# Reordering the first group of a fused layer, and turning w_down's signs by DMA transposes

**Profiler page.** How to read it: one execution, slowest core, us unless ns; L and a number is a source line. 1 busy time by engine, 2 the same in 40 slices (tenths; PEclk the granted TensorE clock), 3 DMA queues, 4 the chain that set the end, 5 groups by cost and what they waited for, 6 DMA issues and landing times.

```text
span 1623.0 us, 52917 instructions
## 1 busy us (share of the span) xinstructions
PE 1597.7 (98%) x23076; PEld 797.3 (49%) x23076; DVE 1050.4 (65%) x1746; ACT 715.4 (44%) x881; POOL 346.9 (21%) x286
## 2 busy tenths in 40 slices
PE   6998999999999999999999999999999999999999
PEld 3554554545445454554545545454554445545454
DVE  7865775757667475775757667475775757667473
ACT  4373634526354351634526354352634526354351
POOL 2022121221312122121221312122121221312120
PEclk9999999999999999999999999999999999999999
DMA  8001001010110101001010110102001010110100
GB/s 331 28 2 53 28 17 39 28 54 28 46 36 2 54 28 54 28 16 40 28 54 28 42 40 2 53 28 54 28 15 41 28 54 28 40 41 3 53 2 27
DMA packets 85699, 65.02 MB, mean 40 GB/s; under 512 B 64880, under 2 KB 64880, under 8 KB 84976
## 3 DMA queue, kind: packets, MB, share of 16 engines
q1 hardware_dynamic: 85488, 61.62, 12.4%
HBM read 29.10 MB, written 16.78 MB: 28 GB/s over the span
## 4 chain that ended last, share of the span: by engine, by line
PE 92%; ACT 0%; DVE 0%; issue 0%
PE proj L338 29%; PE ud L393 28%; PE ud L354 26%; PE ov L377 4%; PE sc L366 4%; PE ud L403 0%; ACT wdT L893 0%; DVE region L718 0%
## 5 line engine op out<-in xcount | busy, mean ns | idle before, releaser
L338 PE MATMUL proj<-wq,xT 128*128 128x512 f16 x2160 | 496.1, 379 | 0.5 <-issue 0.2
L354 PE MATMUL ud<-xT,wuT 128*128 128x512 f16 x2048 | 475.6, 381 | 3.8 <-issue 3.7
L393 PE MATMUL ud<-wdT,region 128*128 128x512 f16 x2048 | 454.2, 380 | 4.3 <-ACT wdT L893 4.3
L338 PEld LDWEIGHTS proj<-wq,xT 128*128 128x128 f16 x2160 | 207.0, 98 | 248.2 <-issue 5.0
L393 PEld LDWEIGHTS ud<-wdT,region 128*128 128x128 f16 x2048 | 198.3, 98 | 237.8 <-ACT wdT L893 4.5
L354 PEld LDWEIGHTS ud<-xT,wuT 128*128 128x128 f16 x2048 | 196.9, 98 | 237.7 <-issue 7.5
L1070 POOL TENSOR_TENSOR region<-region 128x512 f32<-128x512 f32 x105 | 150.1, 1430 | 764.1 <-DVE region L683 764.1
L930 ACT ACTIVATE region<-ud 128x512 f32<-128x512 f32 x240 | 143.3, 597 | 321.3 <-PE ud L354 320.6
L676 DVE SCALAR_TENSOR_TENSOR region<-region 128x1024 f16<-128x1024 f32 x120 | 147.0, 1225 | 178.5 <-ACT region L945 178.5
L718 DVE SCALAR_TENSOR_TENSOR region<-ud,hn,region 128x512 f32<-128x512 f32 x64 | 48.0, 751 | 216.6 <-PE ud L393 216.0
L614 DVE SCALAR_TENSOR_TENSOR region<-proj,ln,bias 128x512 f32<-128x512 f32 x180 | 132.9, 738 | 85.2 <-PE proj L338 85.2
(11 more groups left out here) (141 smaller groups left out, 1206.8 us busy)
## 6 DMA issues: line engine op xcount, KB each, us to landing
out_dram<-region SPq DMA_DIRECT2D x64, 256.0 KB, 2.2
x_next<-in_L_attn_x_dram SPq DMA_DIRECT2D x15, 1024.0 KB, 5.5
region<-in_L_ffn_w_up_dram SPq DMA_DIRECT2D x4, 1024.0 KB, 14.7
region<-in_L_ffn_w_down_dram SPq DMA_DIRECT2D x4, 1024.0 KB, 14.9
region<-in_L_attn_W_qkv_dram SPq DMA_DIRECT2D x3, 1024.0 KB, 11.2
x_next<-in_L_attn_x_dram SPq DMA_DIRECT2D x4, 256.0 KB, 3.5
xT<-xs SPq DMA_TRANSPOSE x60, 2.8
bias<-in_L_attn_b_qkv_dram SPq DMA_DIRECT2D x1, 768.0 KB, 9.1
```

Of the source, the lines that this page charges most:

```text
L338: last = pe.matmul(proj[n % 2][:], xT[:, part, c, i * P:(i + 1) * P], wq16[:, wpart, c, col * C:(col + 1) * C], start=(k == 0), stop=(k == ...
L354: last = pe.matmul(ud[f % 2][:], wuT[:, c, f * P:(f + 1) * P], xT[:, part, c, :], start=(c == 0 and part == 0), stop=(c == CC - 1 and part ...
L393: last = pe.matmul(ud[i % 2][:], hT[:, part, f, i * P:(i + 1) * P], wdT[:, f, :], start=(f == 0 and part == 0), stop=(f == FC - 1 and part ...
```

**Starting point.**

| what | value |
|---|---|
| median of 3 runs | 1625.2 us (1622.39 to 1625.98) |
| the profiled execution: time, span | 1626.44 us, 1623.0 us |
| TensorE (PE) products busy | 1597.7 us, 98% |
| VectorE (DVE) busy | 1050.4 us, 65% |
| ScalarE (ACT) busy | 715.4 us, 44% |
| GpSimd (POOL) busy | 346.9 us, 21% |

**Reference program.**

```python
def _ternary_linear(x, w):
    alpha = jnp.mean(jnp.abs(w))
    w_t = jnp.sign(w) * (jnp.abs(w) > 0.5 * alpha).astype(w.dtype)
    w_q = w + jax.lax.stop_gradient(w_t - w)
    rms = jnp.sqrt(jnp.sum(x * x, axis=-1, keepdims=True)) / jnp.sqrt(jnp.asarray(d, x.dtype))
    return jnp.einsum('bsd,fd->bsf', x / (rms + EPS), w_q)
# attention of one token: 16 heads of 32
qkv = x @ W_qkv + b_qkv                  # 512 -> 3 x 512
k = jax.nn.softmax(k, axis=-1)
attn = jnp.einsum('bnhd,bngd->bnhg', q * SCALE, k)
out = jnp.einsum('bnhg,bngd->bnhd', attn, v)
# feed-forward: w_up is 2048 x 512, w_down 512 x 2048
h = jax.nn.gelu(_ternary_linear(x, w_up), approximate=False)
ffn = _ternary_linear(h, w_down)
# the whole, with xn the layernorm of x
x = x + attention(xn) + ffn(xn)
```

**Change tried.** Group 0 gets another order on all engines. The first load of w_qkv is issued behind the first tile of x. TensorE runs 48 products of the identity with itself first. The sums of w_up are taken on ScalarE ahead of the casts of x and of the sums of w_down. w_up's masks are turned two banks at a time between projections and early up products. The sums over partitions go to the ud banks, and the turns use the tp banks alone. w_down's signs are made as one float16 array, (w > t) - (w < -t), by two operations of VectorE for each quarter, and four DMA transposes write them to wdT.

```diff
 # sync
+            sp.dma_start(x_next[:, 0], x_groups[0][:, 0]).then_inc(x0_in[0], 16)
+            load_w(0, 1)
+            for i in range(1, TILES):
+                sp.dma_start(x_next[:, i], x_groups[0][:, i]).then_inc(x0_in[i], 16)
...
+            def turn_down():
+                sp.wait_ge(wt_turned, 16)
+                for c in range(CC):
+                    sp.wait_ge(dn_ready, c + 1)
+                    sp.dma_start_transpose(wdT[:, :, c * P:(c + 1) * P], pre["dn"][:, c]).then_inc(wdT_in[c], 16)
...
                     sp.dma_start(x_next[:], x_groups[s + 1]).then_inc(x_loaded, 16)
+                    if isinstance(s, int) and s == 0:
+                        turn_down()
 # tensor, first_group
+                for n in range(48):
+                    pe.matmul(flat["sc"][:, 0:P], ident[:], ident[:], start=True, stop=True)
                 turn_x(0)
                 project_first(0, 0, 1)
+                project_first(0, 1, 0)
                 for i in range(1, TILES):
                     turn_x(i)
...
+                project_first(2, 0, 1)
+                turn_weights(0, 1)
+                scores(0, 1)
+                project_first(2, 1, 0)
+                weight_sums(1)
+                turn_weights(2, 3)
+                weigh(0, 1)
+                project_first(2, 2, 2)
...
-                turn_weights(2)
-                scores(0, 3)
...
-                pe.wait_ge(wt_out, 12)
+                pe.wait_ge(pre_thr, 4)
+                turned = {1: (10, 11), 2: (12, 13), 3: (14, 15)}
                 for f in range(FC):
-                    if f == 4:
-                        turn_weights(3)
-                    if f == 12:
-                        pe.wait_ge(wt_out, 16)
+                    if f % 4 == 0:
+                        pe.wait_ge(wt_out, f + 4)
                     up(0, f)
+                    if f == 0:
+                        scores(0, 3)
+                    if f in turned:
+                        turn_weights(*turned[f])
                     if f == 1:
                         weigh(0, 3)
-                    if f in (7, 9, 12, 15):
-                        turn_weights({7: 4, 9: 5, 12: 6, 15: 7}[f])
-                pe.wait_ge(wt_out, 32)
+                for c in range(CC):
+                    pe.wait_ge(wdT_in[c], 16)
                 down_phase(0)
 # vector
+            def signs_down(c):
+                w, signs = pre["wdn"][:, c], pre["dn"][:, c]
+                dve.wait_ge(wt_turned, 4 * c + 4)
+                dve.tensor_scalar(signs, w, nthr[:, 1:2], None, ALU.is_lt).then_inc(dn_step, 1)
+                dve.wait_ge(dn_step, c + 1)
+                dve.scalar_tensor_tensor(out=signs, in0=w, scalar=thr[:, 1:2], in1=signs,
+                                         op0=ALU.is_gt, op1=ALU.subtract).then_inc(dn_ready, 1)
 # scalar, first_group
-                for p in range(8):
-                    gelu(0, 2 * p)
-                    gelu(0, 2 * p + 1)
-                    h_hi(0, p)
-                    square(0, p)
-                    if p in (1, 3, 4, 6):
-                        weights_out({1: 3, 3: 4, 4: 5, 6: 6}[p])
-                weights_out(7)
+                for f in range(FC):
+                    gelu(0, f)
+                    if f == 1:
+                        weights_out(*turned[f])
+                    if f % 2:
+                        h_hi(0, f // 2)
+                        square(0, f // 2)
+                    if f in turned and f > 1:
+                        weights_out(*turned[f])
```

More of the change, by code:

```diff
@@ L125, in layer_kernel @@
         up_pos_at = CC * 3 * C + 2 * FC * C
-        pre.update(carve(region[:, up_pos_at:], {"dn": ((2, 2, FF), F16)}))
+        pre.update(carve(region[:, up_pos_at:], {"dn": ((CC, FF), F16)}))
         pre["up_neg"] = wdT
@@ L158, in layer_kernel @@
         x_banks = [flat[n] for n in ("tp0", "tp1", "ud0", "ud1")]
-        w_bank_names = [("tp0", "ud0", "ud1")[n % 3] if n < 12 else ("tp0", "tp1", "sc", "ov")[n % 4] for n in range(32)]
-        sum_bank = flat["tp1"]
+        xf0 = [xf[:, 0], xf[:, 1]] + [xs[:, n].rearrange("p a c -> p (a c)").bitcast(F32) for n in range(2)]
+        w_bank_names = [("tp0", "tp1")[n % 2] for n in range(16)]
+        sum_banks = [ud[0][:, 0:4], ud[1][:, 0:4]]
         w_max, up_sums, dn_sums = parts[:, 0:3], parts[:, 5:9], parts[:, 9:13]
@@ L185, in layer_kernel @@
         wq_hi_ready, wq_lo_ready = sem("wq_hi_ready"), sem("wq_lo_ready")
-        masks_ready = sem("masks_ready")
+        masks_ready, dn_ready, dn_step = sem("masks_ready"), sem("dn_ready"), sem("dn_step")
+        wdT_in = [sem(f"wdT_in{c}") for c in range(CC)]
         wt_turned = sem("wt_turned")
@@ L223, in _, with load_w @@
         def _(sp):
-            for i in range(TILES):
-                sp.dma_start(x_next[:, i], x_groups[0][:, i]).then_inc(x0_in[i], 16)
             w_rows = w_qkv.rearrange("(c p) n -> p c n", p=P)
             b_rows = b_qkv.rearrange("(a n) -> a n", a=1).partition_broadcast(P)
-            for m, col in enumerate((1, 0, 2)):
+            def load_w(m, col):
                 sp.dma_start(pre["wqkv"][:, :, col * C:(col + 1) * C],
                              w_rows[:, :, col * C:(col + 1) * C]).then_inc(wqkv_in[m], 16)
-                if m == 0:
-                    sp.dma_start(bias[:].rearrange("p a b -> p (a b)"), b_rows).then_inc(bias_in, 16)
+            sp.dma_start(x_next[:, 0], x_groups[0][:, 0]).then_inc(x0_in[0], 16)
+            load_w(0, 1)
+            for i in range(1, TILES):
+                sp.dma_start(x_next[:, i], x_groups[0][:, i]).then_inc(x0_in[i], 16)
+            sp.dma_start(bias[:].rearrange("p a b -> p (a b)"), b_rows).then_inc(bias_in, 16)
+            load_w(1, 0)
+            load_w(2, 2)
             for c in range(4):
@@ L272, in _, with turn_weights @@
         def _(pe):
-            def turn_weights(chunk):
-                for n in range(4 * chunk, 4 * chunk + 4):
-                    quarter = n % 4
+            def turn_weights(first, last_one):
+                for n in range(first, last_one + 1):
+                    chunk, quarter, bank = n // 4, n % 4, w_bank_names[n]
                     if quarter == 0:
                         pe.wait_ge(masks_ready, 2 * chunk + 2)
-                    bank = w_bank_names[n]
                     if bank in w_bank_names[:n]:
                         pe.wait_ge(wt_out, n - w_bank_names[:n][::-1].index(bank))
[L282 to L287, removed]
                     for m in range(4):
                         for k in range(2):
[L290 to L294, removed]
+                            src = pre[("up_pos", "up_neg")[k]][:, 4 * chunk + m, quarter * P:(quarter + 1) * P]
                             last = pe.matmul(flat[bank][:, m * P:(m + 1) * P], src,
@@ L302, in turn_x @@
                 for c in range(CC):
-                    last = pe.transpose(x_banks[i][:, c * P:(c + 1) * P], xf[:, i % 2, c * P:(c + 1) * P], ident32[:])
+                    last = pe.transpose(x_banks[i][:, c * P:(c + 1) * P], xf0[i][:, c * P:(c + 1) * P], ident32[:])
                 last.then_inc(x_turned, 1)
@@ L308, in weight_sums @@
                 pe.wait_ge((up_sum_done, dn_sum_done)[n], 4)
[L309 to L312, removed]
+                pe.wait_ge(xT_ready, 4)
+                pe.matmul(sum_banks[n], ones32[:], (up_sums, dn_sums)[n], start=True, stop=True).then_inc(sums_done, 1)
             def project_first(i, m, col):
@@ L434, in first_group @@
                 pe.wait_ge(consts_made, 5)
+                for n in range(48):
+                    pe.matmul(flat["sc"][:, 0:P], ident[:], ident[:], start=True, stop=True)
                 turn_x(0)
                 project_first(0, 0, 1)
+                project_first(0, 1, 0)
                 for i in range(1, TILES):
                     turn_x(i)
-                project_first(0, 1, 0)
                 project_first(0, 2, 2)
[L441 to L454, removed]
@@ L455, in first_group @@
-                turn_weights(2)
-                scores(0, 3)
+                project_first(1, 0, 1)
+                scores(0, 0)
+                project_first(1, 1, 0)
+                weight_sums(0)
+                weigh(0, 0)
+                project_first(1, 2, 2)
+                project_first(2, 0, 1)
[5 more added lines that the diff above has]
+                weigh(0, 1)
@@ L457, in first_group @@
+                project_first(2, 2, 2)
+                project_first(3, 0, 1)
+                turn_weights(4, 5)
+                scores(0, 2)
+                project_first(3, 1, 0)
+                turn_weights(6, 7)
+                weigh(0, 2)
+                project_first(3, 2, 2)
+                turn_weights(8, 9)
                 pe.wait_ge(xlo_ready, 4)
-                pe.wait_ge(wt_out, 12)
+                pe.wait_ge(pre_thr, 4)
+                turned = {1: (10, 11), 2: (12, 13), 3: (14, 15)}
@@ L527, in threshold @@
                 dve.wait_ge(sums_done, n + 1)
```

(104 more changed lines are left out.)

**Predicted.** TensorE was taken to set the time, busy 1597.7 of 1623.0 us. Savings in group 0 of 3.6 + 3.7 + 2.5 + 6.5 + 4.3 = 20.6 us led to a forecast of 1604.5 us, range 1595 to 1615.

**Effect.** The kernel needs nearly the same time, 0.44% less.

The changed kernel takes 1617.26 us (median of 6 runs, 1616.47 to 1618.16), the kernel before 1624.99 us (median of 6 runs, 1622.39 to 1625.98). The ratio is 0.9956, with a 95% interval of 0.9946 to 0.9966: 7.7 us less, where 20.5 us were forecast. The profiled execution of the changed kernel took 1617.89 us, and its span is 1615.8 us.

What follows compares the result with a forecast made beforehand.

Steps and rivals of the forecast that it cites:

- afterwards the fifteen other groups run as before: After group 0's first down product, at 128.08 us, the change was claimed to leave the fifteen other groups as they were.
- Group 0, 20.6 us less: TensorE loses time in five places before group 0's first down product; removing these was to save 20.6 us.
- 3.57 us of waiting for the sums of w_up: In group 0 TensorE waits 3.57 us for w_up's sums, which ScalarE takes late; taking them earlier was to save 3.6.
- 3.73 us of idle time before the up products: TensorE stands 3.73 us before group 0's first up product; 3.7 us were counted as saved.
- 2.5 for a lower clock: The two products after the first up product take 6.11 us, four later ones 7.16; about 2.5 us lost to lower clock.
- 6.5 for the turns of w_down: Four turns of w_down on TensorE between up products, 1.6 us each; moving them to DMA was to save 6.5 us.
- 4.3 for the wait for their copies: Before the down products TensorE waits 4.3 us for ScalarE's copies of w_down's turns; this was to go.
- VectorE's work for w_down holds up Gelu: about 3 us: VectorE's sign work, crowded into the first half of the up products, may stall late up products some 3 us.
- an earlier, faster first projection gives about as much back: Group 0's first projection, earlier and faster, may give back about as much as the some 3 us of stalls.
- Transposes in 12 to 23 us, hidden behind the up products: Four double-size DMA transposes of w_down should need 12 to 23 us in a row; about 20 us of up products hide them.
- The way to a slower kernel that was named: If each large transpose took over 11 us, down products start after 128 us, kernel near 1630 us; chance of slower 0.04.

**Why the prediction missed.**

The prediction reckoned 20.6 us off group 0, said that the fifteen later groups run as before, and gave 1604.5 us, 1595 to 1615. The kernel took 1617.3 us.

- **The step that failed: "afterwards the fifteen other groups run as before".** They did not. From the first projection of group 1 to the end they took 1474.9 us instead of 1465.2, so 9.7 us came back. The main cause of the small gain is the place of TensorE's loop in its instruction stream. The change took 160 TensorE instructions out of group 0 (weight loads counted), and so moved the loop over the later groups from instruction 3,346 to 3,186. The stalls inside its bursts lie on a grid of 256 instructions, and from its new place one round of the loop touches 13 such stretches instead of 12. The instruction queue brought 217 packets instead of 204, and TensorE stalled at the top of the loop and inside a burst of 32 x 32 products. With the loop put back to its old place by small filler products, and all else of the change kept, the fifteen groups took 1465.6 us, with 204 packets; the kernel took 1612.0 us, fillers of 2.65 us included. With the kernel before moved by such fillers to the same place within a stretch, and nothing else changed, they took 1472.3 us, with 218 packets, and the kernel 1632.0 us instead of 1625.3, fillers of about 1.6 us included (an estimate from their 34 ns a pass). That shows from both sides that the place of the loop is the cause; that the stalls are instructions which come late is read from the grid and from the packets. The page "Runtime: NRT & Kernel Launch" of the Trainium skill, section "Instruction fetch mechanics", gives the block of 256 instructions, with which the stalls here agree, and calls the cost of crossing into the next "mostly hidden". Here too most crossings show no stall; the two places in each round that do, the jump back to the first product and one crossing inside a burst, cost 0.69 us together on average (a round took 98.15 us, and 97.46 in the kernel before).
- **Group 0, 20.6 us less.** It became 16.9 us shorter. Up to the first up product 7.3 us were counted (3.57 us of waiting for the sums of w_up, and 3.73 us of idle time before the up products), and 10.0 were gained. From there to the down products 13.3 us were counted (2.5 for a lower clock, 6.5 for the turns of w_down, 4.3 for the wait for their copies), and 6.6 were gained (45.3 us became 38.6). What is missing there is mainly the time for which VectorE held up Gelu (below), and 1.29 us of scores that now stand behind the first up product. The turns were read a little short: one takes 1.78 us (102.31 to 104.09), not 1.6.
- **The 3.73 us of idle time before the up products.** That it went looks like luck. In the kernel before, the first up product is instruction 2,238, on the same grid of 256 on which the stalls of the changed kernel lie, and TensorE went on 2.46 us after a packet of the instruction queue began, as it did behind those stalls. In the changed kernel this border falls into the fourth tile's scores, which show no stall. So the idle time, and the 2.5 us of lower clock behind it, look like late instructions and not like a fault of group 0's order; no run tests this alone.
- **VectorE's work for w_down holds up Gelu: about 3 us, and an earlier, faster first projection gives about as much back.** The mechanism was right and the size too small. The two waits were 2.43 and 0.98 us, near the forecast; but behind the first of them two up products ran at a mean granted clock of 0.68 and lost another 1.8 us. With the second pass of the signs left out, the waits and the slow products were gone, the down products started 4.6 us earlier, and the kernel took 5.3 us less. The second passes took 11.2 us of VectorE (2.35, 2.35, 3.24 and 3.24), between 78.8 and 100.9 us. The earlier projection did come, as the first scores start at 25.17 us instead of 29.06; but the stall of 2.96 us in these scores, and the projection of 5.40 us behind it, which takes 3.70 elsewhere, took that back.
- **Transposes in 12 to 23 us, hidden behind the up products.** Each landed 4.3 us after its issue. The third and the fourth waited for VectorE's signs, so the four took some 20 us from the first issue (85.2 us) to the last landing (about 105.2 us), 6 us before they were needed. The way to a slower kernel that was named stayed closed.

With the later groups at their old length, the changed kernel would have taken about 1617.3 - 9.7 = 1607.6 us, an estimate that lies inside the range. What is left open is why only one crossing inside the round stalls, while other bursts are crossed without one, and why the kernel before, moved to the same place within a stretch, lost 7.1 us and not 9.7.

**What to carry to other kernels.**

When a change takes instructions out of the code ahead of a long loop, the loop itself can become slower or faster, although none of its lines is touched. Compare the length of one round before and after, and the packets of the instruction queue; if they differ, a few small products as padding ahead of the loop can find a better place, and 20 of them gave 1610.2 us here instead of 1617.3. When work is taken off the engine that sets the time, add up what the other engines still have to do in the shorter stretch: VectorE's unchanged work became the limit there. And a wait of TensorE can cost more than its length: the products behind it ran at a lower clock here and took 1.8 us more.

**What the runs showed of the hardware.**

- A loop of 2,921 TensorE instructions, weight loads counted, is fetched anew in every round: one stretch of 256 more per round gave 13 or 14 packets of the instruction queue more over 14 rounds (217 or 218 against 204), and 0.51 to 0.69 us a round.
- Stalls that the profile puts down to "issue" can be instructions that come late. Inside bursts of small products they lay at multiples of 256 counted instructions from each other (one of 0.40 us 256 and one of 0.86 us 6 x 256 behind one of 2.96 us in the first scores, which fell while the weights were still being loaded). These three, and the 19 listed in the later groups of the changed kernel, ended 2.3 to 3.3 us after a packet of the instruction queue began.
- Passes of 32 x 32 products that follow each other on the same rows last 34 ns each (80 in 2.71 us); those of the scores, over four places of the array, about 10 ns (128 in 1.29 us).
- Behind a wait of 2.43 us the mean granted clock was 0.68 over the next 5.4 us, and two up products took 5.31 us, where two of the later ones took 3.5; with the wait gone, so was the slow stretch.
- A DMA transpose of 128 x 2048 float16 values landed in 4.3 us (median of four), less than twice the 2.8 us of half its size.
